# FFN softmax: sixteen ScalarE exponentials from PSUM with a bias and an accumulated sum, in place of one exponential between two VectorE passes

### What does this kernel compute?

```python
def _L0_ffn_ref(x, Wq, Wk, Wv, Ws, Wd, Wo):
    H, DH, E, K = (16, 64, 8, 2)
    scale = DH ** (-0.5)
    q = jnp.einsum('btc,hdc->bhtd', x, Wq)
    k = jnp.einsum('btc,hdc->bhtd', x, Wk)
    gate_v = jnp.einsum('btc,hec->bthe', x, Ws)
    w, sel = jax.lax.top_k(gate_v, K)
    mix_v = jnp.einsum('bthk,bthke->bthe', jax.nn.sigmoid(w), jax.nn.one_hot(sel, E, dtype=x.dtype))
    proj_v = jnp.einsum('btc,edc->bted', x, Wv)
    v = jnp.einsum('bthe,bted->bhtd', mix_v, proj_v)
    scores = jnp.einsum('bhid,bhjd->bhij', q * scale, k)
    probs = jax.nn.softmax(scores, axis=-1)
    attn = jnp.einsum('bhij,bhjd->bihd', probs, v)
    gate_o = jnp.einsum('btc,hec->bthe', x, Wd)
    _, sel_o = jax.lax.top_k(gate_o, K)
    mask_o = jax.nn.one_hot(sel_o, E, dtype=x.dtype).sum(axis=3)
    return jnp.einsum('bthe,bthd,efd->bthf', mask_o, attn, Wo).sum(axis=2)

x = x + _L0_xattn_ref(_layernorm(x), ctx_1024, ctx_1024, ...)
x = x + _L0_ffn_ref(_layernorm(x), ...)
```

### What does the change do?

The difference, its tile `sh` and the row sums on VectorE go. ScalarE takes the exponentials straight from the scores in PSUM, as 16 instructions of 56 columns, each with its row's minimum as the bias (one value per partition) and with the sum of its 56 results written to its column of `rs`. The exponentials now wait for the minima and for the reciprocal of the pair before; the reciprocal waits for the exponentials.

```diff
--- before.py
+++ after.py
@@ -182,7 +182,6 @@
 
         smn = sb("smn", [P, 2 * K16])
         e_sb = sb("e_sb", [P, K16, 2, SLOT])
-        sh = sb("sh", [P, 2, K16, S])
         rs = sb("rs", [P, K16 * 2])
         rinv = sb("rinv", [P, K16 * 2])
         eT = sb("eT", [P, K16, P])
@@ -735,10 +734,15 @@
 
             def exponentials(pair):
 
-                after(act, f_sub, pair + 1)
+                after(act, f_mx, pair + 1)
                 after(act, f_et, pair)
-                after(act, f_rs, pair)
-                act.activation(e_sb[:, :, :, 0:S].rearrange("p k b j -> p b k j"), sh[:, :, :, :], ACT.Exp, scale=-1.0).then_inc(f_e, 1)
+                after(act, f_ri, pair)
+                for b in range(2):
+                    for k in range(K16):
+                        last = act.activation(e_sb[:, k, b, 0:S], ps[:, b, S * k:S * k + S], ACT.Exp,
+                                              bias=smn[:, K16 * b + k:K16 * b + k + 1], scale=-1.0,
+                                              accum_out=rs[:, 2 * k + b:2 * k + b + 1])
+                last.then_inc(f_e, 1)
 
             def output(pair):
 
@@ -1053,21 +1057,12 @@
             def differences(i):
 
                 after(dve, f_s, i + 1)
+                after(dve, f_e, i)
                 dve.tensor_reduce(smn[:, :], ps[:, 0:2, 0:8 * S].rearrange("p b (k j) -> p b k j", j=S), AX.X, ALU.min).then_inc(f_mx, 1)
-                dve.wait_ge(f_mx, i + 1)
-                after(dve, f_e, i)
-                dve.tensor_tensor(sh[:, :, :, :], ps[:, 0:2, 0:8 * S].rearrange("p b (k j) -> p b k j", j=S),
-                                  smn[:, :].rearrange("p (b k) -> p b k", b=2).unsqueeze(3).broadcast_to((P, 2, K16, S)),
-                                  ALU.subtract).then_inc(f_sub, 1)
-
-            def row_sums(i):
+
+            def shares(i):
 
                 after(dve, f_e, i + 1)
-                dve.tensor_reduce(rs[:, :], e_sb[:, :, :, 0:S].rearrange("p k b j -> p (k b) j"), AX.X, ALU.add).then_inc(f_rs, 1)
-
-            def shares(i):
-
-                after(dve, f_rs, i + 1)
                 dve.reciprocal(rinv[:, :], rs[:, :]).then_inc(f_ri, 1)
                 after(dve, f_ri, i + 1)
                 after(dve, f_pv, i + 1)
@@ -1096,8 +1091,6 @@
                     low_projections(i + 1)
                     mixing(i + 1)
                     differences(i + 1)
-                if has(i):
-                    row_sums(i)
                 if has(i + 2):
                     low_tokens(i + 2)
                 if has(i):
```

### What does the profiler show before the change?

One profiled execution on the slowest core, in us unless ns is written; L12 is line 12 of the kernel. 1 busy time (PEld: TensorE's weight loads), 2 busy tenths in 40 slices (PEclk: granted clock), 3 DMA queues, 4 the chain that ended last, 5 costly groups with the idle time before them and its releaser, 6 DMA issues.

```text
span 436.5 us, 23962 instructions
## 1 busy us (share of the span) xinstructions
PE 381.5 (87%) x10123; PEld 329.2 (75%) x10123; DVE 348.4 (80%) x760; ACT 284.9 (65%) x435; POOL 140.7 (32%) x159
## 2 busy tenths in 40 slices
PE   1777888999999999867699799999999999999784
PEld 1566777888888888745488688888888888888673
DVE  6987777799899997258489589999999999999822
ACT  3677666778887884446376377666776667776531
POOL 8456577688898885300000000000000000000000
PEclk9999999899999999969699899999999999999987
DMA  7964799545654200003726735765656756557540
GB/s 159 368 234 145 212 393 340 198 144 177 208 191 144 72 1 2 3 1 91 227 84 178 216 125 159 232 169 176 206 160 215 204 151 212 181 180 231 152 175 11
DMA packets 63761, 73.39 MB, mean 168 GB/s; under 512 B 41192, under 2 KB 52200, under 8 KB 63720
## 3 DMA queue, kind: packets, MB, share of 16 engines
q1 hardware_dynamic: 63720, 72.81, 53.0%
HBM read 62.52 MB, written 10.27 MB: 167 GB/s over the span
## 4 chain that ended last, share of the span: by engine, by line
PE 64%; ACT 14%; issue 8%; DVE 5%; DMA 4%; SPq 3%; POOL 0%; ACTq 0%; DVEq 0%; POOLq 0%
PE ps L1369 6%; PE ps L1168 6%; PE ps L1396 6%; PE ps L1385 6%; PE ps L1436 5%; ACT pf L607 4%; PE ps L1407 3%; ACT v_sb L725 3%; DMA ctxf_all<-pj_dram 3%; PE ps L1333 3%; PE ps L1453 3%; PE ps L1342 3%; PE ps L1201 3%; PE ps L1344 2%; PE ps L1343 2%
## 5 line engine op out<-in xcount | busy, mean ns | idle before, releaser
L554 POOL TENSOR_TENSOR y_all<-y_all,x_all x16 | 7.3, 456 | 240.3 <-ACT y_all L746 240.3
L487 POOL TENSOR_TENSOR nat<-ctxf_all,nat 128x640 f16<-128x640 f32 x32 | 55.0, 1718 | 26.7 <-ACT nat L596 26.6
L1168 PE MATMUL ps<-ident,nat 128*128 128x128 f16 x768 | 57.4, 225 | 5.5 <-DVE ctxT L851 2.8
L493 POOL TENSOR_TENSOR p<-pf,p 128x672 f16<-128x672 f32 x32 | 55.1, 1722 | 20.6 <-ACT p L610 20.4
L596 ACT CAST nat<-ctxf_all 128x1536 f16<-128x1536 f32 x32 | 47.5, 1483 | 7.6 <-PE ps L1217 4.6
L1168 PEld LDWEIGHTS ps<-ident,nat 128*128 128x128 f16 x768 | 45.8, 100 | 8.2 <-issue 6.8
L851 DVE COPY ctxT<-ps 128x1024 f16<-128x1024 f16 x64 | 42.4, 682 | 2.1 <-PE ps L1168 2.0
L607 ACT ACTIVATE pf<-ps 128x672 f32<-128x672 f32 x32 | 23.7, 741 | 27.3 <-PE ps L1201 27.3
L1342 PE MATMUL ps<-xn,mT 128*128 128x112 f16 x256 | 40.5, 215 | 0.0
L1343 PE MATMUL ps<-xn,mT 128*128 128x112 f16 x256 | 40.3, 214 | 0.0
L1344 PE MATMUL ps<-xn,mT 128*128 128x112 f16 x256 | 40.3, 214 | 0.0
(11 more groups left out here) (169 smaller groups left out, 1159.2 us busy)
## 6 DMA issues: line engine op xcount, KB each, us to landing
ctxf_all<-in_ctx_dram SPq DMA_DIRECT2D x32, 704.0 KB
ctxf_all<-dv_dram SPq DMA_DIRECT2D x16, 952.0 KB, 4.8
ctxf_all<-dm_dram SPq DMA_DIRECT2D x16, 896.0 KB, 4.6
ctxf_all<-pj_dram SPq DMA_DIRECT2D x16, 256.0 KB, 5.0
pj_dram<-ctxf_all SPq DMA_DIRECT2D x16, 224.0 KB, 3.0
ctxf_all<-in_ctx_dram SPq DMA_DIRECT2D x32, 46.0 KB
dv_dram<-e_sb SPq DMA_DIRECT2D x2, 512.0 KB, 5.0
dm_dram<-e_sb SPq DMA_DIRECT2D x2, 512.0 KB, 5.8
```

The lines of the kernel that those rows point to most:

```text
L487: pool.tensor_tensor(nat[k][:, 1, 7 * C:], ctxf[k][:, 7 * C:], nat[k][:, 0, 7 * C:], ALU.subtract).then_inc(natlo2, 1)
L493: pool.tensor_tensor(p16[:, 1, :, b, 0:S], pf[b][:, :, :], p16[:, 0, :, b, 0:S], ALU.subtract).then_inc(plo, 1)
L1168: last = pe.transpose(ps[:, (3 * b + c) % 2, :].bitcast(F16)[:, P * (j % 8):P * (j % 8) + P], nat[k][:, j // TK, C * (j % TK):C * (j % TK) ...
```

### What were the times without the change?

| | |
|---|---|
| median of 3 runs | 438.04 us (437.74 to 440.53) |
| profiled execution | 438.26 us, span 436.5 us |
| busy | PE 381.5 us (87%), DVE 348.4 us (80%), ACT 284.9 us (65%), POOL 140.7 us (32%) |
| exponentials of two successive pairs start | 305.11 and 318.50 us |

### What did the forecast say?

The prediction took a ring through ScalarE, VectorE and a nearly full TensorE as the bound: exponentials ending 3.4 us later in each of 16 pairs, 438 + 16 x 3.4 = 493 us, range 466 to 520.

### What happened to the run time?

Slower: a run takes 11.4% more time than it did.

The changed kernel takes 486.48 us (median of 4 runs, 485.05 to 488.09) beside 437.89 us for the kernel before in the same comparison: a ratio of 1.114, 95% interval 1.108 to 1.120, so it is slower, by 48.6 us. Its profiled execution took 487.71 us, with a span of 484.6 us.

The account below looks back on a forecast made before the run.

Parts of the forecast that it names:

- The ring: FFN loop, one turn per pair: exponentials, TensorE transposes, key products, scores, VectorE minimum, exponentials again; a later end moves it almost one for one.
- The slack: Between the exponentials' end at 306.06 and TensorE's transposes, said to start at 306.29: 0.23 us.
- The relief of VectorE: Difference and row sums, about 1.1 us each, leave VectorE; the freed 2.2 us were to become idle.
- the earlier start: Exponentials on ScalarE start at about 304.7 instead of 305.11, after waiting for the reciprocal: a gain of 0.4 us.
- The spacing: Start to start of the 16 exponentials of 56 columns on ScalarE: 0.30 us, so 16 take 4.8 us.
- The price of the bias column: Bias read per partition in each small exponential: 0.25 us spacing at 56 columns, against 0.10 without such operands.
- The price of the accumulation: Summing each small exponential's results into a column: 0.05 us added to the spacing, an estimate without a profile row.
- 16 pairs times 3.4 us: FFN loop total: each of 16 pairs pays for exponentials ending 3.4 us later, added to 438 for 493 us.
- The way to no loss: Biases fetched ahead, accumulation free: 16 exponentials follow at 0.09 us, end near 306.1, time 438 us; within 1% given 4%.

### Why was the prediction right, and where its terms were not?

**The main cause.** Sixteen small exponentials, each with a bias read per partition and a read of the accumulator, hold ScalarE for 4.72 us a pair where one exponential of 896 columns took 0.95, and TensorE, which was busy 13.21 of 13.40 us a pair, must wait for their end (2.58 us a pair in the steady loop). With one 896-column exponential from PSUM in their place, and the same waits ahead of it, the kernel took 435.14 us beside 435.65 before the change (ratio 0.997, 0.993 to 1.002): nothing else in the change costs time that can be measured. By the runs the 4.72 us are 1.43 us of accumulator reads (the block is 3.29 us without them), 1.40 us for the bias columns (1.89 us with a constant bias), and 1.89 us for 16 plain exponentials.

**The ring moves almost one for one.** The prediction said that the kernel's engines are bound in a ring and that a later end of the exponentials moves it almost one for one. Measured from the copy of the values, the end came 3.34 us later, and the pair (at the full clock) grew from 13.40 us to between 16.54 and 16.59, by about 3.16. With the bias but with the sums back on VectorE (449.45 us in its one run) the end came 1.20 us later and the pair was about 1.03 us longer. Between these two kernels, in both of which TensorE waits, the end differs by 2.14 us and the pair by 2.13. With a constant bias as well, the end was 0.19 us earlier than before the change and the pair the same.

**The slack was read from the wrong row.** The prediction let TensorE start its transposes 0.23 us after the exponentials end. The row that it read, at 306.29 us against an end at 306.06, is the load of the first weights (PEld); the transposes themselves start at 306.71, 0.65 us after that end, right behind matmuls of another product, and TensorE does not wait for the exponentials at all. The kernel before (PE rows of one pair):

```profile
305.86 1.02 PE L1453 MATMUL ps<-fwvT,xnT 128*112 128x512 f32 x2
306.71 1.04 PE L1333 MATMUL ps<-ident,e_sb 128*128 128x128 f32 x8
```

That is 3.94 us after the copy of the values. With one exponential it is 3.95, although the exponentials end 0.46 us earlier: TensorE's own order sets it there. In the changed kernel it is 6.69 us, only 2.75 later. The other 0.4 us of the pair's growth come behind the transposes: from their start to the next copy of the values it is 9.90 us in place of 9.46. ScalarE's copy of the transposed exponentials (L684) now stands behind work that the exponentials have held up, and TensorE waits for it in the middle of its key products, which it did not do before (0.30 us):

```profile
329.81 0.22 PE L1335 MATMUL ps<-xn,mT 128*128 128x112 f16 x1 [0.30 <-ACT eT L684]
```

So the step of almost one for one held by a slack of about 0.6 us at the transposes, less about 0.4 us that a second wait takes back, and not by a slack of 0.23 us.

**The relief of VectorE pays only as the earlier start.** The prediction gave 0.4 us to the earlier start and left VectorE's freed time idle. The start came 0.43 us earlier (1.91 us after the copy in place of 2.34), and in the changed kernel this counts in full, since its pair follows the end of the exponentials. VectorE's busy time fell from 12.27 to 10.2 us a pair, and that alone gives nothing: the run with one exponential had both gains and none of the costs, and was not measurably faster, as TensorE was busy 13.2 us of its pair of 13.4.

**The spacing was right in sum, wrong in its parts.** The forecast was 0.30 us from one exponential to the next: 0.25 for a small activation with a bias column, where it allowed 0.10 for one without, and 0.05 for the accumulation. Measured: 0.28, of which 0.19 up to the read of the accumulator and 0.09 behind it. The price of the bias column was too large, 0.15 against 0.09 us; it was read from two other activations, with SBUF as their source, and whether the source explains the difference was not tried. The price of the accumulation was an estimate with no row behind it and too small, 0.05 against 0.09 us. The Trainium skill, "ScalarE: Activation LUTs", section "What ACT_TABLE_LOAD costs", says that each per-partition pointer operand adds about 93 ns to an ACTIVATE. The two runs that differ in the bias alone agree: 3.29 against 1.89 us for 16, 88 ns each.

**Too many pairs were charged.** The sum was 16 pairs times 3.4 us, 55 us. Between the 16 copies of the values lie 15 intervals, and their differences add up to 49.0 us (254.0 us after, 205.0 before). Thirteen of them grew by 3.1 us or more. The first block of exponentials lies ahead of the first copy and costs nothing there: it ends 3.6 us later, yet that copy comes 0.9 us earlier, as TensorE in the kernel before stood there for 3.28 us on a transfer. One interval did not grow (17.66 against 17.69 us), for the same reason: there the kernel before waits 2.57 us on a transfer, and in the changed kernel no wait on a transfer shows. This wait stands in the one trace of the kernel before; the traced execution with one exponential has none in that interval (13.65 us), so how regular it is stays open. The last interval grew by 0.9 only: its exponentials end 2.35 us later after the copy, but TensorE had already idled for 1.99 us before these transposes, with no releaser that the profile shows. The rows of the kernel before, first for the interval that did not grow, then for the last one:

```profile
243.25 2.48 PE L1385 MATMUL ps<-ctxf_all 128*64 128x56 f16 x96 [2.57 <-DMA ctxf_all<-pj_dram]
...
414.84 1.87 PE L1333 MATMUL ps<-ident,e_sb 128*128 128x128 f32 x8 [1.99 <-issue]
```

The changed kernel, last interval:

```profile
462.78 1.80 PE L1326 MATMUL ps<-ident,e_sb 128*128 128x128 f32 x8 [2.81 <-ACT e_sb L742]
```

**The clock was left out.** The prediction had no term for TensorE's clock. In seven of the intervals the difference is 4.0 to 4.2 us, not 3.15. In each such pair of the steady loop TensorE sits idle for 2.58 us before the transposes of the exponentials, and these and the matmuls behind them then run slower, at the lower of its two clock levels (1.2 and 2.4 GHz). Timeline of the changed kernel in such a pair, and three stretches: the wait and the matmuls behind it, then the matmuls behind the wait of the pair before (length, busy time and count of PE, PEld, DVE, ACT and POOL, granted TensorE clock, DMA share, GB/s):

```profile
343.81 1.97 PE L1326 MATMUL ps<-ident,e_sb 128*128 128x128 f32 x8 [2.58 <-ACT e_sb L742]
345.58 0.30 PE L1335 MATMUL ps<-xn,mT 128*128 128x112 f16 x1
345.67 0.30 PE L1336 MATMUL ps<-xn,mT 128*128 128x112 f16 x1
...
346.97 0.21 PE L1335 MATMUL ps<-xn,mT 128*128 128x112 f16 x1
347.02 0.21 PE L1336 MATMUL ps<-xn,mT 128*128 128x112 f16 x1
```

```profile
341.00:343.60 2.60, 0.23 (x1) 0.00 (x0) 0.25 (x1) 2.60 (x21) 0.00 (x0) 0.99 0.87 356
343.80:347.60 3.80, 3.79 (x36) 3.73 (x37) 2.69 (x6) 2.65 (x6) 0.46 (x1) 0.59 0.14 47
...
327.50:330.80 3.30, 3.00 (x52) 2.83 (x51) 2.47 (x6) 3.07 (x6) 0.45 (x1) 1.00 0.06 17
```

The eight transposes take 1.97 us where the pair before took 1.10, and the key products start every 0.09 us and later every 0.05. In the other pairs the same wait of 2.58 us leaves the clock at 1.00; why it falls in every second one only stays open. With 40 matmuls put into the wait all pairs of the steady loop took 16.54 to 16.58 us at a clock of 1.00 (483.88 us in all, as 4.7 us were lost again behind the loop). So the clock is worth about 1.0 us in seven intervals, 7 us in all. The Trainium skill, "TensorE: Matmul & The Clock Gate", section "Part 1: The HAM clock gate (the "warmup" mystery)", says that the default state is the throttled one and that activity releases it; the filled wait agrees.

**The sum as it should have been.** Thirteen intervals at 3.16 us are 41 us, the clock adds 7, the last interval 0.9: 49 us. The first copy comes 0.9 us earlier, which leaves 48.1 us between the spans of the two traces; the medians differ by 48.6. The three pairs too many (10 us) and 3.4 in place of 3.16 us for the others (3 us) were for the most part cancelled by the missing clock (7 us), so that 493 us came close to 486.48; that closeness is partly luck.

**The way to no loss was real.** The prediction named as its strongest opposite that the biases come ahead for free and the accumulation costs nothing, with 438 us. Neither is so for these instructions: 0.09 us each. But the run with a constant bias and the sums on VectorE comes close to that case, with 16 exponentials 0.12 us apart, and took 436.64 us (ratio 1.003, 0.998 to 1.007).

### What carries over to other kernels?

Before a wide ScalarE operation is cut into many small ones, price the start-to-start spacing of the small one with all its extras: in this kernel 56 columns cost 0.12 us plain, 0.21 us with a per-partition bias, and 0.30 us with an accumulated sum too (blocks of 16, divided by 16). Work taken from an engine pays only as far as it brings forward what the bound chain waits for: with one exponential, 2.0 us a pair less on VectorE changed nothing that could be measured. Take TensorE's start from the row of its matmuls, not from that of its weight loads, which run ahead of them. When a change makes a nearly full TensorE wait, look at the granted clock behind the wait, and count the pairs that really pay.

### What was not expected of the hardware?

- An exponential with an accumulated sum shows as two instructions, an ACTIVATE and an ACTIVATION_READ_ACCUMULATOR, and the second adds 0.09 us to the spacing. Its profiled duration of 0.19 to 0.30 us is longer than that, as it overlaps its neighbours.
- In a back-to-back series the profiled duration of the same instruction grows from 0.30 to 0.39 us while the spacing stays 0.28. The durations overstate what it costs: 74.2 and 62.3 us of busy time in the page are 75.5 us of ScalarE together (16 blocks of 4.72).
- The same idle time of 2.58 us ahead of the same work lowered TensorE's clock in every second pair and not in the others (0.90 and 1.00 over the pair).
